# Second layer's attention: two mixes back to back, eight probability buffers, two groups of stacked heads held

## What was changed

The order of the work: a mix after every second step becomes two mixes after every fourth. The float32 probability buffers go from four to eight. Of the four groups of heads, two are held in on-chip memory and not three, so that the third is loaded when the first has been used and the fourth when the second has.

```diff
@@ -612,7 +612,8 @@
                         act.activation(pieces[:, m, 1, CH * c:CH * (c + 1)], rest[:, u % 2, :], ACT.Copy).then_inc(middle_done, 1)


-BUFS = 3
+BUFS = 2
+PROBS = 8


 def softmax_schedule():
@@ -647,12 +648,12 @@
         if tops and rest and rest[0][0] == "close":
             tops.append(rest.pop(0))
             turn_at = (n + 2, tops[-1][1])
-        if m % 2 and n >= 3:
-
-            order += tops[:1] + [("mix", (n - 3) // steps, (n - 3) % steps)] + tops[1:]
+        if n % 4 == 1 and n >= 5:
+
+            order += tops[:1] + [("mix", i // steps, i % steps) for i in (n - 5, n - 3)] + tops[1:]
         else:
             order += tops
-    order += [("mix", blocks - 1, steps - 2), ("spread", blocks - 1, 0), ("divide", blocks - 1, 0)]
+    order += [("mix", blocks - 1, steps - 4), ("mix", blocks - 1, steps - 2), ("spread", blocks - 1, 0), ("divide", blocks - 1, 0)]
     return order


@@ -665,16 +666,16 @@
     R = 96
     ROWS = 4 * 4
     blocks, units, steps = 4 * NC, ROWS * NC, 2 * NT
-    names = ("ones_set zeros_set v_cleared v_done v_copied loaded_0 loaded_1 loaded_2 top_scored top_found closed turned high_done "
+    names = ("ones_set zeros_set v_cleared v_done v_copied loaded_0 loaded_1 top_scored top_found closed turned high_done "
              "rest_done middle_done low_done laid_out scored exped mixed emptied spread log_done inverted divided")
-    tiles = [("probs_t", [P, 4, 2 * CH], F32),
+    tiles = [("probs_t", [P, PROBS, 2 * CH], F32),
              ("tops", [P, 2, ROWS, NC], F32), ("neg_max", [P, ROWS], F32), ("max_pieces", [ROWS, 3, P], BF16),
              ("rest", [ROWS, P], F32), ("log", [P, CH], F32), ("inv", [P, CH], F32)]
-    with phase(nc, names, tiles) as (ones_set, zeros_set, v_cleared, v_done, v_copied, loaded_0, loaded_1, loaded_2, top_scored, top_found,
+    with phase(nc, names, tiles) as (ones_set, zeros_set, v_cleared, v_done, v_copied, loaded_0, loaded_1, top_scored, top_found,
                                      closed, turned, high_done, rest_done, middle_done, low_done, laid_out, scored, exped,
                                      mixed, emptied, spread, log_done, inverted, divided, probs_t, tops, neg_max,
                                      max_pieces, rest, log, inv):
-        loaded = (loaded_0, loaded_1, loaded_2)
+        loaded = (loaded_0, loaded_1)

         ring = [e for e in order if e[0] in ("top", "turn", "spread")]
         slot = {e: n for n, e in enumerate(ring)}
@@ -739,8 +740,8 @@
                         dst = queries(slice(R + a, R + a + 1), b).rearrange("p j (t q) -> p (j t) q", q=P)
                         sp.dma_start(dst, max_pieces[:, a, :]).then_inc(laid_out, 16)
                     sp.wait_ge(laid_out, 48 * (b + 1))
-                    if b == NC:
-                        load_group(BUFS)
+                    if b in (NC, 2 * NC):
+                        load_group(b // NC - 1 + BUFS)

             @block.tensor
             def _(pe):
@@ -786,7 +787,7 @@
                             pe.wait_ge(emptied, b)
                         for j in range(4):
                             mm = pe.matmul(k.bank(7)[32 * j:32 * j + 32, :], v_pad[:, m // 2, 4 * g + j, :],
-                                           probs_t[:, (m + j // 2) % 4, CH * (j % 2):CH * (j % 2 + 1)],
+                                           probs_t[:, (m + j // 2) % PROBS, CH * (j % 2):CH * (j % 2 + 1)],
                                            start=(m == 0), stop=(m == steps - 2))
                         mm.then_inc(mixed, 2)
                     elif kind == "step":
@@ -813,9 +814,9 @@
                     if kind == "step":
                         n = steps * b + m
                         act.wait_ge(scored, n + 1)
-                        if n >= 4:
-                            act.wait_ge(mixed, n - 3)
-                        act.activation(probs_t[:, n % 4, :], k.psum[:, 2 * CH * (n % 2):2 * CH * (n % 2) + 2 * CH], ACT.Exp,
+                        if n >= PROBS:
+                            act.wait_ge(mixed, n - PROBS + 1)
+                        act.activation(probs_t[:, n % PROBS, :], k.psum[:, 2 * CH * (n % 2):2 * CH * (n % 2) + 2 * CH], ACT.Exp,
                                        scale=8.0 ** -0.5).then_inc(exped, 1)
                     elif kind == "spread":

```

## What the kernel has to compute

```python
qkv = jnp.einsum('bsd,ed->bse', x, w_qkv)
q, k, v = jnp.split(qkv, 3, axis=-1)
q, k, v = (t.reshape(B, S, H, hd).transpose(0, 2, 1, 3) for t in (q, k, v))
q = _apply_rope(q, cos_emb, sin_emb)
k = _apply_rope(k, cos_emb, sin_emb)
scores = jnp.einsum('bhqd,bhkd->bhqk', q, k) / jnp.sqrt(jnp.asarray(hd, x.dtype))
attn = jax.nn.softmax(scores, axis=-1)
out = jnp.einsum('bhqk,bhkd->bhqd', attn, v)
out = out.transpose(0, 2, 1, 3).reshape(B, S, D)
return jnp.einsum('bsd,ed->bse', out, w_out) + b_out
```

## The kernel as it stood

| what | value |
|---|---|
| median of three runs | 3378.27 us |
| the profiled execution, its own time | 3354.91 us |
| its span | 3353.1 us |
| mean granted TensorE clock, share of full | 0.94 |
| steps of this attention, first to last start | 249.7 to 982.4 us |
| window 430 to 940 us: TensorE busy | 507.55 of 510 us |
| same window: VectorE, ScalarE busy | 463.34, 350.49 us |
| same window: granted TensorE clock | 1.00 |

### One profiled run, no edit

How to read it: one execution, slowest core, us unless ns; L and a number is a source line. 1 busy time by engine, 2 the same in 40 slices (tenths; PEclk the granted TensorE clock), 3 DMA queues, 4 the chain that set the end, 5 groups by cost and what they waited for, 6 DMA issues and landing times. The chain is left out here.

```text
span 3353.1 us, 43738 instructions
## 1 busy us (share of the span) xinstructions
PE 2915.6 (87%) x15302; PEld 1348.9 (40%) x15334; DVE 2062.4 (62%) x3748; ACT 1740.4 (52%) x3494; POOL 367.3 (11%) x307
## 2 busy tenths in 40 slices
PE   6459999999997887898656699999999999969999
PEld 3212322323223463374323345545455455434444
DVE  4558999999926753963463476676676766733222
ACT  4306666666664553563432366575665665732222
POOL 0320000000004312520000301011011010004000
PEclk8859999999998998998887799999999999989999
DMA  0250020000001001000021201011010110033000
GB/s 22 77 76 1 1 29 1 1 1 1 1 1 59 13 2 50 26 2 7 10 89 35 62 15 38 4 36 37 3 39 14 25 39 1 1 105 72 0 0 13
DMA packets 70462, 84.69 MB, mean 25 GB/s; under 512 B 13243, under 2 KB 55653, under 8 KB 69733
## 3 DMA queue, kind: packets, MB, share of 16 engines
q1 hardware_dynamic: 64932, 74.56, 9.8%
q10 hardware_dynamic: 5312, 7.34, 0.7%
HBM read 52.23 MB, written 4.26 MB: 17 GB/s over the span
## 5 line engine op out<-in xcount | busy, mean ns | idle before, releaser
L818 ACT ACTIVATE probs_t<-psum 128x1024 f32<-128x1024 f32 x512 | 498.1, 1021 | 307.2 <-PE psum L799 306.9
L842 DVE TENSOR_REDUCE tops<-psum 128x1 f32<-128x512 f32 x960 | 606.8, 684 | 68.5 <-PE psum L772 65.0
L1760 ACT ACTIVATE probs<-psum,neg_max,unscale_l3a 128x512 f32<-128x512 f32 (+3 forms) x640 | 452.2, 713 | 114.3 <-DVE neg_max L1806 112.6
L1797 DVE TENSOR_REDUCE tops<-psum 128x1 f32<-128x512 f32 (+2 forms) x576 | 351.2, 619 | 164.6 <-PE psum L1651 161.6
L1678 PE MATMUL psum<-mats,probs 128*128 128x128 f32 x2176 | 335.1, 278 | 14.0 <-ACT probs L1760 4.7
L772 PE MATMUL psum<-ks_l1a,qs_l1a 96*128 96x512 bf16 x960 | 334.8, 388 | 3.7 <-DVE tops L842 3.7
L1678 PEld LDWEIGHTS psum<-mats,probs 128*128 128x128 f32 x2176 | 253.4, 141 | 178.0 <-issue 61.6
L1626 PE MATMUL psum<-probs_t,scratch 128*64 128x512 f32 (+3 forms) x1280 | 313.3, 555 | 4.9 <-ACT probs_t L1774 3.9
L799 PE MATMUL psum<-qs_l1a,ks_l1a 99*128 99x512 bf16 x1024 | 305.5, 381 | 7.4 <-DMA qs_l1a<-max_pieces 6.5
L788 PE MATMUL psum<-probs_t,scratch 128*32 128x512 f32 x2048 | 272.7, 605 | 0.6 <-ACT probs_t L818 0.6
L1647 PE MATMUL psum<-scratch,q_parts 128*128 128x512 f16 (+3 forms) x640 | 225.3, 352 | 52.2 <-ACT probs L1760 35.7
(11 more groups left out here) (348 smaller groups left out, 4451.2 us busy)
## 6 DMA issues: line engine op xcount, KB each, us to landing
xpos<-in_const_xpos SPq DMA_DIRECT2D x8, 1024.0 KB, 5.8
q_parts<-halves SPq DMA_DIRECT2D x128, 64.0 KB
scratch<-halves SPq DMA_DIRECT2D x128, 64.0 KB
k_low<-halves SPq DMA_DIRECT2D x128, 64.0 KB
xe_l3f<-combine_dram SPq DMA_DIRECT2D x4, 2048.0 KB, 14.7
qs_l1a<-pieces_dram SPq DMA_DIRECT2D x36, 128.0 KB
ks_l1a<-pieces_dram SPq DMA_DIRECT2D x36, 128.0 KB
w_l2f<-in_L_ffn_w ACTq DMA_DIRECT2D x2, 2048.0 KB, 11.3
```

Source lines behind the costliest of these rows:

```text
L818: act.activation(probs_t[:, n % 4, :], k.psum[:, 2 * CH * (n % 2):2 * CH * (n % 2) + 2 * CH], ACT.Exp, scale=8.0 ** -0.5).then_inc(exped, 1)
L842: dve.tensor_reduce(tops[:, b % 2, m // NC, m % NC:m % NC + 1], ring_bank(e), AX.X, ALU.max)\
L1760: act.activation(probs[:, b % 2, n % 4, CH * j:CH * j + w], k.bank(c % S_BANKS, w), ACT.Exp, scale=unscale[:, h:h + 1], bias=neg_max[:, n ...
L1797: dve.tensor_reduce(tops[:, n % 2, j:j + 1], bank, AX.X, ALU.max).then_inc(part_max, 1)
```

## Forecast, written ahead of the run

TensorE was taken to set the pace where the change acts. The terms 16 + 6 + 9 - 7 made it 24 us slower; allowing for overstated stalls, 3399 us, range 3378 to 3418 us.

## Timing with the edit

The edit hardly moved the run time (+0.46%).

The changed kernel takes 3393.95 us (median of 12 runs, 3390.91 to 3395.89) against 3378.06 us for the kernel before in the same comparison (12 runs, 3365.70 to 3389.93). The ratio is 1.0046, with a 95% interval of 1.0036 to 1.0056. The runs of before spread over 24 us, those of after over 5 us. One of the 13 runs of the kernel before that stand beside the last two experiments ran at a granted clock of 0.55 and took 5016.84 us; it is left out of the numbers here.

A forecast was written before the change was run, and what follows sets the result against it.

The forecast's parts named there:

- the prediction's step: Row-maximum products after a pair: the seventh waits some 0.35 us for VectorE; 5.8 us per four steps against 5.66, costing 16 us.
- The saving itself: Paired mixes on TensorE: 1.85 us against 2 x 0.99 and one entry less, about 0.22 us per four steps, 26 us at most.
- The other side that the prediction named: VectorE's reductions keep up with the burst, the saved switching stays, with the 7 us: 3350 us; chance of faster 0.16.
- The term of the per-block work: Turning of the maxima and copy of the finished block hit the same burst: about 6 us more.
- The tail: Last 42 steps, no maxima left: ScalarE runs dry behind a pair, 5.0 us per four steps against 4.2, 9 us more.
- The term of the start: First block's maxima: with two groups held, one load fewer lies ahead and the 6.5 us wait goes, 7 us off.
- The 3 us that the prediction took off its sum: Whole-kernel total: an allowance of 3 us for the predicted stalls being overstated, giving 3399 us.

The follow-up runs named there:

- the last two experiments: Changed buffers with the order of before: 3352.76 us, ratio 0.9925; changed order with three groups loaded at the start and six probability buffers: 3423.02 us, ratio 1.0144.

## Review

### Why the prediction was right in direction and total, and wrong in two of its terms

The prediction was 3399 us, slower with a chance of 0.72; measured were 3393.95 us. The measured outcome is the sum of two opposite effects, each larger than forecast. The paired order makes this attention's 512 steps 41.1 us longer (732.7 to 773.8 us in the two profiles; with the order changed alone, on six probability buffers and three groups, the kernel took 3423.0 us, a ratio of 1.0144 to before). Holding two groups gives back some 25 to 31 us at the start (with the buffers changed alone the kernel took 3352.8 us, a ratio of 0.9925, 25 us by the ratio and 31 by the medians).

**The main cause of the slowdown is that VectorE cannot empty the three ring banks in the new burst.** The ring is the three PSUM banks that the row-maximum products are written to and that VectorE reduces. This was the prediction's step: after a pair the order puts eight row-maximum products within four steps, the seventh needs the fourth's bank, and TensorE waits some 0.35 us, 5.8 us for four steps against 5.66, 16 us in all. The trace shows the seventh 0.32 us late and 5.85 us for four steps, 22 us in all, the fifth being late by 0.1 us too. With every reduction taken over half of its columns (682 ns down to 419) and TensorE's work unchanged, four steps took 5.46 us and the whole kernel 3335.6 us, 58 us less than the changed kernel (3.8 us of it from an earlier first step); the same edit in the kernel before moved it from 3374.3 to 3369.8 us. The Trainium skill, on its page "Perfetto Trace Analysis", section "Optimization Strategy", says that a gap which keeps coming back on the engine that should be saturated can mean that there are too few buffers in SBUF or PSUM for the next tile. The trace agrees: the wait at the seventh product comes back every 5.85 us in the plain groups, with three PSUM banks in the ring. No run here had more banks.

**The saving itself was real.** The pair was put at 1.85 us and took 1.85, against two mixes of 0.99 to 1.00 us each with one more entry of 0.1 us: 5.46 us for four steps without the waits, against 5.66, is 0.2 us saved, as forecast (0.22). It was simply smaller than the 0.39 us of waits that came with it. The other side that the prediction named, reductions that keep up with the burst, was put at 3350 us; with the shortened reductions it measured 3335.6.

**The term of the per-block work was mis-sized.** The prediction gave 6 us in all to the turning of the maxima and the copy of the finished block. Plain groups (a pair, four steps and eight row-maximum products, nothing else) account for (5.85 - 5.66) x 117 = 22 us of the 32.7 us that the steps with maxima lost, which leaves about 11 us. TensorE's timeline shows where they are: the four steps with the turn take 7.12 us, 1.27 over a plain group, where the turn cost 0.59 before; those with the copy take 6.10, 0.25 over, where the copy cost nothing. That is 0.9 us a block, some 13 us over 14 blocks, twice what was forecast. The saving of the pairs is smaller in all than in the plain groups, too: even with short reductions the paired order saved only about 12 us over this stretch (14.8, of which 3 were the clock's at the first steps) and not the 24 that 117 plain groups would give, since there the turn still cost 0.6 us and the spread 0.2 us more than with single mixes.

**The tail was right.** Forecast: 9 us, as ScalarE runs dry behind a pair once no maxima are left, 5.0 us for four steps. Measured: 5.03 us for four steps, 8.4 us in all, and 8.3 us of it came back in the trace (6.3 us in the medians) when single mixes were put back there.

**The term of the start failed.** The prediction took the 6.5 us wait for the first block's maxima from one trace as the kernel's: "7 us off". In a second profile of the unchanged kernel the wait was 29.5 us, and the first step came at 277.5 us instead of 249.7, with the steps as long as ever (732.6 us). That first profiled execution, at 3354.91 us, was 23 us faster than the kernel's median of 3378 us, which stood in the table and was not asked about. The wait comes from the load of the third group, which stands ahead of the small stores of the first block's maxima in SyncE's queue: in the second profile the stores were issued 13 us after the maxima were ready and took up to 24.5 us to land. The rate of the load differs between executions, and the first step follows it. In four profiles of kernels that load three groups it came at 249.7 us with 76 GB/s, 267.4 with 64, 277.5 with 60 and 279.7 with 59 (165 to 215 us). With two groups held it came at 244.2 us with 67 GB/s and at 247.7 with 58, and the runs of after spread over 5 us where those of before spread over 24.

So the total was near by luck, because two errors cancelled: the order cost 41 us where 31 were forecast (16 + 6 + 9), and the start gave 25 to 31 us where 7 were. The 3 us that the prediction took off its sum, for stalls being overstated, went the wrong way: the stalls were larger than forecast.

What stays open: why the load runs at 76 GB/s in one execution and at 60 in another, and why the turn and the spread cost more between pairs even where VectorE is quick.

### What to carry to other kernels

Batching one engine's work to save its switching also batches what it sends to the others: count the buffers between them over the new, longer period, and compare the burst with the consumer's time for one item and not with its average load. VectorE was 91% busy over the old period and it was the burst, not the average, that stalled TensorE.

When the profiled execution is faster or slower than the median by more than the effect at stake, find where the executions differ before sizing a term from it. A change of two parts is best read by running each part alone: here they were worth -0.75% and +1.44%, and the 0.46% measured for both together hid them.

### What the runs showed of the hardware that was not expected

Two float32 mixes in the four column strips, back to back, hold the array for 1.85 us, where a single one holds it until the next product for 1.00 us: the second follows the first with only 0.85 us added, and the other 0.15 us is paid once for the two.

The rate of one and the same sequence of loads differed by a quarter between executions (76 and 60 GB/s, DMA engines 54% busy in both), and the first step behind it moved by 27.8 us, of the 28.1 us between the two spans. The same program, measured as a change against itself, came out at 1.0018 with an interval of 1.0003 to 1.0033: so with such a start a measured 0.2% is not yet an effect of a change.

A wait can be longer than the trace prints: a product that starts 0.32 us late shows 0.15 us of idle time, since the one before it counts as busy for 0.38 us while a new one could start every 0.22.
